# The order of ScalarE's and TensorE's work in the first batch, and where the next batch is normalised

### What is the reference?

```python
xn = _layernorm(x)                       # (x - mean) / sqrt(var + 1e-5)
# recurrence, per batch, along the tokens
i, f, g = xn @ Wi.T, xn @ Wf.T, xn @ Wg.T
gate = sigmoid(f)
v = silu(i) * (1.0 - gate)
o = scan(o[t] = gate[t] * o[t-1] + v[t])
o = o * rsqrt(mean(o * o) + 1e-5) * gnorm_w * g * sigmoid(g)
rec = o @ Wo.T
# experts
probs = softmax(xn @ w_router)           # 128 experts
topk_p, topk_idx = top_k(probs, 4)
topk_w = topk_p / (sum(topk_p) + 1e-8)
basis = silu(xn @ w_gate) * (xn @ w_up)  # (tokens, 8, 128)
p = amplitudes[..., 0]**2 + amplitudes[..., 1]**2
mix = p / (sum(p) + 1e-8)                # (128 experts, 8)
mixed = einsum(mix[topk_idx], basis)     # (tokens, 4, 128)
ffn = sum over the 4 of (mixed @ w_down) * topk_w * expert_scale[topk_idx]
shared = (silu(xn @ shared_w_gate) * (xn @ shared_w_up)) @ shared_w_down
out = x + rec + ffn + shared
```

### What does the change do?

Four things change.

- The first batch: ScalarE preloads the table set with silu instead of the one with exp, and takes tanh and both silus of the recurrence ahead of the exponentials of the router. VectorE does `recur` and `gate` right behind the first `rank`, then the other ranks, `sum_squares` and `shares`. TensorE's `square_sums(0)` stands between the two units of tile 0. The negation of the down weights on ScalarE and the DMA that adds to it come later.
- The next batch's x: its statistics are taken earlier; GpSimd computes only `rstd`, VectorE an `offset` (minus mean times rstd), and ScalarE writes `xn` as x times rstd plus offset. x of batch b + 2 is loaded at the end of batch b.
- The tiles: `mix_transpose(b, j)` stands behind the second unit of tile j + 1 or the projection of tile j - 1, and each projection one unit later. VectorE's residual and finish move behind the first half of the mix that follows.
- Ranks are split by tile, and GpSimd's gathers are put in another order around its two powers.

```diff
@@ -86,6 +86,7 @@
         mv = sb("mv", [P, NT, 2])
         vareps = sb("vareps", [P, NT])
         rstd = sb("rstd", [P, NT])
+        offset = sb("offset", [P, NT])
         xn = sb("xn", [P, NT, H])
         xT_hi = [sb(f"xT_hi{p}", [P, KC, T], fp32r) for p in range(2)]
         xT_lo = [sb(f"xT_lo{p}", [P, KC, T], fp32r) for p in range(2)]
@@ -171,6 +172,7 @@
         mv_ready = sem("mv_ready")
         moments_ready = sem("moments_ready")
         rstd_ready = sem("rstd_ready")
+        offset_ready = sem("offset_ready")
         xn_ready = sem("xn_ready")
         xt_ready = sem("xt_ready")
         xhi_ready = sem("xhi_ready")
@@ -235,7 +237,7 @@
         input_ps = [[gate_ps[0], gate_ps[1]]] + [[gate_ps[1], wide[1]]] * LAST
         outgate_ps = [[up_ps[0], up_ps[1]]] + [[up_ps[1], wide[0]]] * LAST
         shgate_ps = [[wide[1], wide[0]]] + [[gate_ps[1], wide[1]]] * LAST
-        shup_ps = [[proj, aux]] + [[up_ps[1], wide[0]]] * LAST
+        shup_ps = [[aux, proj]] + [[up_ps[1], wide[0]]] * LAST
         xt_ps = [[aux, proj]] + [wide] * LAST
         router_ps = [aux] + [wide[0]] * LAST
 
@@ -246,7 +248,7 @@
             return NT * b + k
 
         def rstd_at(b, k):
-            return k if b == 0 else 2 + (b - 1) + k
+            return k if b == 0 else 2 + b
 
         x_v = x.rearrange("b (j p) h -> b p j h", p=P)
         out_v = out.rearrange("b (j p) h -> b j p h", p=P)
@@ -271,10 +273,10 @@
             sp.wait_ge(mixw_steps, 6)
             sp.dma_start(table, mixw[:]).then_inc(table_stored, 16)
             for b in range(NB):
-                if 0 < b < LAST:
-                    sp.wait_ge(gated_ready, b * DC + 1)
-                    sp.dma_start(x_sb[(b + 1) % 2][:], x_v[b + 1]).then_inc(x_loaded[b + 1], 16)
                 for j in range(NT):
+                    if j == NT - 1 and b + 2 < NB:
+                        sp.wait_ge(resid_ready, b * NT + NT)
+                        sp.dma_start(x_sb[b % 2][:], x_v[b + 2]).then_inc(x_loaded[b + 2], 16)
                     sp.wait_ge(out_ready, b * NT + j + 1)
                     sp.dma_start(out_v[b, j], out_sb[j][:]).then_inc(out_stored[j], 16)
             for j in range(NT):
@@ -289,13 +291,9 @@
                                     pattern=[[-1, P]], channel_multiplier=1).then_inc(ident_ready, 1)
             pool.wait_ge(neghalf_ready, 1)
 
-            def normalise(b):
+            def whole_rstd(b):
                 pool.wait_ge(moments_ready, moments_at(b, 0))
                 nc.gpsimd.tensor_tensor(rstd[:], vareps[:], neghalf[:], ALU.pow).then_inc(rstd_ready, 1)
-                wait_apart(pool, rstd_ready, rstd_at(b, 1))
-                for j in range(NT):
-                    nc.gpsimd.tensor_scalar(xn[:, j], x_sb[b % 2][:, j], mv[:, j, 0:1], rstd[:, j:j + 1],
-                                            ALU.subtract, ALU.mult).then_inc(xn_ready, 1)
 
             def half_rstd(h):
                 pool.wait_ge(moments_ready, moments_at(0, h))
@@ -326,22 +324,23 @@
                 pool.wait_ge(rouneg2_ready, w - 1)
                 rou_rest(w)
             pool.wait_ge(table_stored, 16)
-            pick(0, 0)
-            pool.wait_ge(downneg_ready, 1)
-            nc.gpsimd.dma_start(down_lo[:], down_w, accum_op=ALU.add).then_inc(downlo_loaded, 16)
-            pick(0, 1)
-            pick(0, 2)
             for b in range(NB):
+                pick(b, 0)
+                pick(b, 1)
+                if b == 0:
+                    pool.wait_ge(downneg_ready, 1)
+                    nc.gpsimd.dma_start(down_lo[:], down_w, accum_op=ALU.add).then_inc(downlo_loaded, 16)
+                if b < LAST:
+                    whole_rstd(b + 1)
+                pick(b, 2)
+                if b > 0:
+                    pick(b, 3)
                 pool.wait_ge(meansq_ready, b + 1)
                 nc.gpsimd.tensor_tensor(rpow[:], meansq[:], neghalf[:], ALU.pow).then_inc(rpow_ready, 1)
                 wait_apart(pool, rpow_ready, b + 1)
                 nc.gpsimd.tensor_scalar(rscale[:], rpow[:], -0.5, 0.0, ALU.mult, ALU.add).then_inc(rscale_ready, 1)
-                if b < LAST:
-                    normalise(b + 1)
-                    if b == 0:
-                        pick(0, 3)
-                    for j in range(NT):
-                        pick(b + 1, j)
+                if b == 0:
+                    pick(0, 3)
 
         @block.scalar
         def _(sc):
@@ -349,7 +348,7 @@
             sc.dma_start(escale_sb[:], escale).then_inc(small_loaded[1], 16)
             sc.dma_start(gnorm_sb[:], gnorm).then_inc(small_loaded[2], 16)
             sc.dma_start(router_sb[:], router_w).then_inc(router_loaded, 16)
-            nc.scalar.preload_act_table_set("exp_and_others")
+            nc.scalar.preload_act_table_set("silu_and_others")
 
             def high(b, h):
                 sc.wait_ge(xt_ready, b * 2 + h + 1)
@@ -420,6 +419,12 @@
             def take_mixedT(b, j):
                 sc.wait_ge(mixedps_ready, b * NT + j + 1)
                 nc.scalar.activation(mixedT_hi[:], aux[:, 0:P], ACT.Copy).then_inc(mixedThi_ready, 1)
+
+            def normalise(b):
+                sc.wait_ge(offset_ready, b)
+                for j in range(NT):
+                    nc.scalar.activation(xn[:, j], x_sb[b % 2][:, j], ACT.Identity, bias=offset[:, j:j + 1],
+                                         scale=rstd[:, j:j + 1]).then_inc(xn_ready, 1)
 
             for b in range(NB):
                 if b == 0:
@@ -436,24 +441,25 @@
                     for d in range(DC):
                         forget(0, d)
                     take_logits(0)
-                    sc.wait_ge(downhi_loaded, 16)
-                    nc.scalar.activation(down_lo[:], down_hi[:].bitcast(fp32), ACT.Copy, scale=-1.0).then_inc(downneg_ready, 1)
+                    for d in range(DC):
+                        inputs(0, d)
+                        outgate(0, d)
                     for j in range(NT):
                         exps(0, j)
                     top_exps(0)
                     for d in range(DC):
-                        inputs(0, d)
-                        outgate(0, d)
+                        square(0, d)
                     for d in range(DC):
                         shared_act(0, d)
                     for d in range(DC):
-                        square(0, d)
+                        gated_high(0, d)
                     unit_act(0, 0, 0)
-                    for d in range(DC):
-                        gated_high(0, d)
+                    sc.wait_ge(downhi_loaded, 16)
+                    nc.scalar.activation(down_lo[:], down_hi[:].bitcast(fp32), ACT.Copy, scale=-1.0).then_inc(downneg_ready, 1)
+                    for d in range(DC):
+                        shared_high(0, d)
                     unit_act(0, 0, 1)
-                    for d in range(DC):
-                        shared_high(0, d)
+                    normalise(1)
                 else:
                     for d in range(DC):
                         for j in range(d * HT, (d + 1) * HT):
@@ -472,10 +478,12 @@
                     for d in range(DC):
                         shared_high(b, d)
                     unit_act(b, 0, 0)
+                    if b < LAST:
+                        normalise(b + 1)
                     unit_act(b, 0, 1)
                 unit_act(b, 1, 0)
+                unit_act(b, 1, 1)
                 take_mixedT(b, 0)
-                unit_act(b, 1, 1)
                 unit_act(b, 2, 0)
                 take_mixedT(b, 1)
                 if b < LAST:
@@ -507,10 +515,9 @@
                 dve.wait_ge(mv_ready, b * NT + js.stop)
                 nc.vector.tensor_scalar(vareps[:, js], mv[:, js, 1], LN_EPS, None, ALU.add).then_inc(moments_ready, 1)
 
-            def stats(b):
-                dve.wait_ge(x_loaded[b], 16)
-                tile_stats(b, slice(0, NT))
-                moments(b, slice(0, NT))
+            def normal_offset(b):
+                dve.wait_ge(rstd_ready, rstd_at(b, 0))
+                nc.vector.scalar_tensor_tensor(offset[:], mv[:, :, 0], -1.0, rstd[:], ALU.mult, ALU.mult).then_inc(offset_ready, 1)
 
             def half_norm(h):
                 dve.wait_ge(rstd_ready, rstd_at(0, h + 1))
@@ -543,9 +550,10 @@
                 dve.wait_ge(top8_ready, b * NT + NT)
                 nc.vector.tensor_scalar(negmax[:], top8[:, :, 0], -1.0, None, ALU.mult).then_inc(negmax_ready, 1)
 
-            def rank(b):
-                for j in range(NT):
-                    nc.vector.max_index(rank8[:, j], top8[:, j], logits[:, j]).then_inc(rank_ready, 1)
+            def rank(b, j):
+                nc.vector.max_index(rank8[:, j], top8[:, j], logits[:, j]).then_inc(rank_ready, 1)
+
+            def shift(b):
                 nc.vector.tensor_tensor(shifted[:], top8[:, :, 0:TOPK], top8[:, :, 0:1].to_broadcast([P, NT, TOPK]),
                                         ALU.subtract).then_inc(shifted_ready, 1)
 
@@ -684,34 +692,42 @@
```

(73 more changed lines are left out.)

### What did one profiled run look like?

The page is one execution under the profiler, slowest core; times in us unless marked ns, Lnnn a source line. Parts: engine busy times, 40 slices in busy tenths (PEclk is TensorE's granted clock), DMA queues, the critical chain, the costliest instruction groups (busy, mean ns, idle before and its releaser), DMA issues.

```text
span 208.0 us, 3150 instructions
## 1 busy us (share of the span) xinstructions
PE 199.4 (96%) x1072; PEld 169.1 (81%) x1072; DVE 160.8 (77%) x439; ACT 87.6 (42%) x174; POOL 101.6 (49%) x106
## 2 busy tenths in 40 slices
PE   7899979699999999999999999999999999999994
PEld 7699757488898888888889788888889878888883
DVE  2877489997787499987788599988868596887764
ACT  2494963114318764213316755123325865121120
POOL 1826877697102777792001778795000787740000
PEclk9999999799999999999999999999999999999999
DMA  4999990001101040000001030000000100000001
GB/s 123 385 408 258 210 164 5 5 0 27 28 2 54 5 104 3 3 3 25 25 1 54 5 103 3 3 4 25 0 25 30 28 3 3 5 5 25 0 25 52
DMA packets 9232, 11.62 MB, mean 56 GB/s; under 512 B 3200, under 2 KB 7424, under 8 KB 9216
## 3 DMA queue, kind: packets, MB, share of 16 engines
q0 software_dynamic: 3488, 5.77, 12.9%
q1 hardware_dynamic: 5152, 5.51, 8.0%
q10 hardware_dynamic: 576, 0.14, 0.3%
HBM read 9.32 MB, written 2.10 MB: 55 GB/s over the span
## 4 chain that ended last, share of the span: by engine, by line
PE 79%; DVE 7%; DMA 6%; ACT 3%; POOL 2%; issue 2%; DVEq 0%; POOLq 0%
PE gate_ps L856 20%; PE up_ps L856 20%; PE wide L775 12%; PE proj L782 9%; DMA down_hi<-down_w 5%; PE up_ps L775 4%; PE gate_ps L775 4%; PE wide L798 3%; PE up_ps L782 2%; DVE mixed L629 2%; DMA x_sb<-x 1%; PE wide L790 1%; POOL rou_hi L312 1%; PE aux L868 1%; PE aux L873 1%
## 5 line engine op out<-in xcount | busy, mean ns | idle before, releaser
L308 POOL DMA_INDIRECT picked<-mix_table,rank x64 | 66.3, 1037 | 69.9 <-DVE rank L548 51.8
L418 ACT ACTIVATE act<-gate_ps 128x512 f32<-128x512 f32 x32 | 19.1, 597 | 76.9 <-PE gate_ps L856 76.9
L629 DVE SCALAR_TENSOR_TENSOR mixed<-basis,coef,mixed 128x128 f32<-128x128 f32 x112 | 40.6, 363 | 4.0
L614 DVE TENSOR_TENSOR basis<-act,up_ps 128x512 f32<-128x512 f32 x32 | 21.9, 685 | 14.9 <-ACT act L418 14.8
L856 PE MATMUL gate_ps<-rou_hi,xT_hi 128*128 128x512 f32 x64 | 26.9, 421 | 1.7 <-DMA rou_lo<-routed_w 1.4
L856 PE MATMUL gate_ps<-rou_hi,xT_lo 128*128 128x512 f32 x64 | 25.9, 404 | 0.0
L856 PE MATMUL up_ps<-rou_hi,xT_lo 128*128 128x512 f32 x64 | 25.8, 404 | 0.0
L856 PE MATMUL gate_ps<-rou_lo,xT_hi 128*128 128x512 f32 x64 | 25.7, 401 | 0.0
L856 PE MATMUL up_ps<-rou_hi,xT_hi 128*128 128x512 f32 x64 | 25.6, 400 | 0.0
L856 PE MATMUL up_ps<-rou_lo,xT_hi 128*128 128x512 f32 x64 | 25.5, 398 | 0.0
L856 PEld LDWEIGHTS gate_ps<-rou_hi,xT_hi 128*128 128x128 f32 x64 | 12.2, 191 | 4.9 <-issue 2.3
(11 more groups left out here) (204 smaller groups left out, 466.8 us busy)
## 6 DMA issues: line engine op xcount, KB each, us to landing
rou_hi<-routed_w POOLq DMA_DIRECT2D x4, 512.0 KB, 7.5
rou_lo<-routed_w POOLq DMA_DIRECT2D x4, 512.0 KB, 9.9
out<-out_sb SPq DMA_DIRECT2D x16, 128.0 KB, 1.7
x_sb<-x SPq DMA_DIRECT2D x3, 512.0 KB, 6.5
picked<-mix_table,rank POOLq DMA_INDIRECT x64, 2.2
rec_st<-rec_w SPq DMA_DIRECT2D x3, 256.0 KB, 5.8
down_hi<-down_w POOLq DMA_DIRECT2D x1, 640.0 KB, 10.4
down_lo<-down_w POOLq DMA_DIRECT2D x1, 640.0 KB, 7.5
```

Source lines behind the costliest of these rows:

```text
L308: nc.gpsimd.indirect_dma_start(picked[:, j, e], None, table, bass.IndirectOffsetOnAxis(rank8[:, j, e:e + 1], 0)).then_inc(picked_loaded[j] ...
L418: nc.scalar.activation(act[u][:], gate_ps[u][:], ACT.Silu).then_inc(act_ready[u], 1)
L614: nc.vector.tensor_tensor(basis[u][:], act[u][:], up_ps[u][:], ALU.mult).then_inc(basis_ready[u], 1)
L629: nc.vector.scalar_tensor_tensor(m[:], basis[u][:, k * P:(k + 1) * P], c, m[:], ALU.mult, ALU.add).then_inc(mix_steps, 1)
```

### How fast was the old version?

| | before |
|---|---|
| time, median of 3 | 208.48 us (207.79 to 209.07) |
| profiled execution, its own time | 209.8 us |
| its span in the profile | 208.0 us |
| PE busy | 199.4 us (96%) |
| PEld busy | 169.1 us (81%) |
| DVE busy | 160.8 us (77%) |
| ACT busy | 87.6 us (42%) |
| POOL busy | 101.6 us (49%) |
| mean granted TensorE clock | 0.992 |

### What was predicted before the run?

TensorE was taken to bound the kernel, busy 199.4 of 208.0 us, with gains only in the first batch. Terms: -3.7 (wait and clock) + 1.0 (new stall) - 1.3 (time already waited) = -4.0, giving 204.5 us, range 202.8 to 206.6.

### Faster or slower?

The edit saved 1.1% of the run time.

The changed kernel took 206.56 us (median of 10 executions, 204.75 to 207.39), the kernel before, measured beside it, 208.72 us (207.79 to 209.98). The ratio is 0.9886, with a 95% interval of 0.9849 to 0.9924: faster by 1.1%, or 2.2 us.

What follows compares the result with a forecast made beforehand.

Steps and rivals of the forecast that it cites:

- The waits for the mean square (1.99 us) and behind it go: First batch, ahead of the first transposition: silus first bring the sum near 26, removing TensorE's 1.99 us wait.
- The 1.43 us for the low half of a routed weight stay: First batch: TensorE's 1.43 us wait is left, the weight's DMA issuing at about the same time; later down DMA may help.
- A new stall of about 1 us can appear ahead of tile 2, from ScalarE's normalisation: First batch: ScalarE normalises batch 1 before tile 1's first silu, waiting for the offset behind VectorE's low parts; +1.0 us.
- Most of the 1.7 us that the lower clock costs come back: Around the first wait, clock at 0.90 and 0.76 loses 1.7 us; most returns, 3.7 us together with the 1.99.
- The square sums fall into time already waited (1.3 us with a late basis), and the extra table load into ScalarE's idle time: First batch: square sums and a late basis (0.2 us) give about -1.3 us; the table load lies in ScalarE's idle time.
- In the later batches nothing that other engines save counts: Batches 1 to 3: TensorE hardly waits, so the gain must come from the first batch.
- The later transpositions: First batch: transposition a unit later, with earlier silus and sums, removes the 1.99 us and most clock loss, 3.7 us.
- The way to be slower, through x landing late and holding TensorE in batches 1 and 2: x of batch b + 2 late, TensorE held 2 us each: 210.5 us; slower by over 1% had chance 0.05.

### Why was the prediction right in its range, and where its steps missed?

The forecast was 204.5 us, a gain of 4.0, with a range of 202.8 to 206.6; the changed kernel took 206.56 us, a gain of 2.2 (ratio 0.9886, 0.9849 to 0.9924), 0.04 us inside the range's upper end. That the range held is luck: the change also brought about 0.8 us from a cause that the forecast did not have, a new tile (below), and without it the time would lie outside.

The main cause of the measured outcome is the first batch's order. In the kernel before, TensorE waited there 1.99 us for the mean square, which comes from VectorE's recurrence. VectorE had waited 2.54 us for the exponentials, which its list used ahead of the recurrence, and 1.02 us more for the silus, which stood behind the exponentials and a table load on ScalarE. With the silus first, the mean square is there at 32.31 and not 38.49 us. With this order, the old tile order and GpSimd writing `xn` of batches 2 and 3 the kernel took 204.01 us; with only the unused tile and nothing reordered it took 208.02 us. These two were timed together. So the first batch's order, with the normalisation of batch 1 on ScalarE behind it, is worth 4.0 us; the profiles show the difference ahead of the router of batch 1, which starts at 55.77 against 60.10 us. That holds for the first batch's moves as a bundle (silus, recurrence, ranks, square sums, the negation and DMA of the down weights, statistics and normalisation); the silus' place alone wasn't timed, and its part is argued from the timelines. The changed kernel shows only about 2.2 us in all, because its own lists take over half of that back, by runs that weren't timed side by side: with `normalise(1)` moved behind the first silu of tile 1 it took 204.45 us, 2.1 less than as changed, and with the old tile order as well 204.01 us, 2.6 less.

Of the time that the changed kernel gains, about 0.8 us are not the order's but a new tile's: 0.6 us in the two periods from router to router and 0.2 us behind the last router.

Point by point:

- *The waits for the mean square (1.99 us) and behind it go.* Right.
- *The 1.43 us for the low half of a routed weight stay.* Off by 0.7 us in the changed kernel's profiled execution: the second unit of tile 0, which needs that weight, starts at 28.75 us and in the kernel before at 29.46. But this varies by execution and not with the order: it starts at 28.68 to 28.85 us in five of the eight profiles and at 29.41 to 29.46 us in three, and both groups hold the old first batch and the new. Moving the down weights' DMA alone changed nothing (208.57 us, ratio 0.9989).
- *A new stall of about 1 us can appear ahead of tile 2, from ScalarE's normalisation.* The mechanism was right, the size was not: the stall measured 2.00 us. VectorE waits 1.14 us of it for the silu behind the normalisation, about what was forecast. The rest is VectorE's own list, its low parts and coefficients, which the forecast did not price: with the normalisation one place later 0.7 us is left.
- *Most of the 1.7 us that the lower clock costs come back.* This is the step that failed. The forecast had its own new stall in the sum and still let the clock stay up. Its 1.7 us were also more than there was to win in a usual execution: they were read from one that took 209.8 us, and of the 30 executions of the kernel before that were timed beside the experiments 13 had a mean clock of 0.997 or more, with a median 0.9 to 1.0 us below that of the others. In the profiled execution of the changed kernel it fell to 0.66 over 5 us, 1.7 us lost, right behind the new 2.0 us wait, and six of its ten executions show it in their mean clock and take about 1.3 us more than the rest. In three kernels whose profiles show no wait over 0.7 us between tile 0 and tile 2, all 12 executions had a mean clock of 0.999 or 1.000. The Trainium skill, page "TensorE: Matmul & The Clock Gate", section "HAM oscillation — how this bites in real kernels", tells how waits of TensorE for a DMA make the clock fall, so that the next products start cold. The trace agrees that a fall comes behind a wait, here one for VectorE: the products were 0.43 us apart soon after it and 0.23 before it. It doesn't come each time: with the new tile order alone in the kernel before, the profiled execution kept its clock through a wait of 1.83 us.
- *The square sums fall into time already waited (1.3 us with a late basis), and the extra table load into ScalarE's idle time.* Right for the square sums. They stood between 32.35 and 33.69 us, a wait of 0.23 us for VectorE's basis included; now they stand in the time that TensorE waited for the routed weight. With the normalisation one place later, an execution in which the weight came as late as before, the unit behind them started at 29.45 us, as in the kernel before without them (29.46), and 0.72 us of wait was left. For the table load the outcome was right and not the reason: there are two loads of 1.28 us, at 20.36 and 24.48, and ScalarE works almost without a pause from 16.86 to 30.6 us, but TensorE waits for nothing between 25.1 us and the stall ahead of tile 2. The Trainium skill, page "ScalarE: Activation LUTs", section "What ACT_TABLE_LOAD costs", gives about 1283 ns for the load and 1380 ns more for a drain. The first number is this trace's 1.28 us. The second isn't seen here: the last silu ends at 20.35 and the first exponential starts at 21.66, so the switch took 1.3 us in all.
- *In the later batches nothing that other engines save counts.* Right for the one part that was tried: with GpSimd or with ScalarE writing `xn` of batches 2 and 3 the kernel took 204.01 us.
- *What the forecast left out:* the change declares a new tile, and that alone makes TensorE faster. With only this tile, unused, the kernel before took 208.02 against 209.31 us (0.9928, 0.9897 to 0.9959), and the period of a batch went from 47.56 to 47.29 us. So a part of the gain, about 0.8 us by the periods, has nothing to do with the reordering.
- *The later transpositions.* The forecast had the order of the tiles as a part of what removes the wait. Alone, it changes nothing (209.28 against 209.03 us, ratio 1.0016): the wait only moves from the transposition to tile 2. With the early silus the old order does at least as well (204.01 us), as the projection then covers VectorE's lateness.
- *The way to be slower, through x landing late and holding TensorE in batches 1 and 2.* It didn't occur. VectorE's only waits for x in the changed kernel are 2.8 us for the first batch's, as before, and 0.5 us for the second's, in time that it had idled before.

Put together for the two profiled executions, as an estimate: 4.0 us forecast, less 1.0 for the longer stall, less 1.7 for the clock, plus 0.7 for the weight's arrival and 0.8 for the tile, makes 2.8 us; their spans differ by 3.1. Between the medians it is 2.2 us, as the profiled execution of the kernel before took 1.1 us more than its median.

### What carries over to other kernels?

When several engines run fixed lists, follow the late result back through all of them before moving the instruction that waits: here moving the transposition alone was worth nothing, and the first batch's lists, with the silus ahead of the exponentials, 4 us. When work is put into an idle stretch of another engine, look at what stands behind it in that engine's list and what it waits for itself; here 2 us of work with a 4 us wait in front held the next tile's silu. Time a change beside a version that has only its new buffers, or a change of placement is read as a gain of the reordering.

### What did the runs show of the hardware that wasn't expected?

- The place of tiles in SBUF changes TensorE's speed. This is inferred from two kernels in which no instruction differs, only one tile is more. One unused [128, 4] float tile ahead of `xn` and the transposed x took 0.27 us off each 47.56 us batch, with no wait of TensorE in either kernel. The lead grows evenly: of the kernel with the unused tile over the kernel before it goes from 0.82 us at 66.7 to 1.32 us at 159.2. The product-by-product difference of starts between the kernel before and the changed kernel with the old tile order, whose instructions on TensorE come in the same order in these batches, goes from 4.90 to 5.40 us between 60.9 and 158.7 us, without a jump, in products with shared and routed weights alike. Which of the tiles behind it matters, and which address is the good one, wasn't tried. The Trainium skill, page "SBUF — State Buffer", section "Operand start alignment", states the rule for a legal start, a multiple of the element size. Both placements are legal, and no run here shows what more makes one faster.
- Behind the same wait the clock falls in some executions and not in others. A wait of 2.0 us in the first batch was followed by the lower clock in part of the executions of one kernel: 6 of 10 of the changed kernel, at about 1.3 us each. Taking the longest wait down to 0.7 us also took away the spread: 204.2 to 204.56 us in four executions against 204.75 to 207.39 in ten.
- The arrival of the same loads differs by 0.7 us between executions (the negation of the down weights started at 18.86, 18.89 and 19.57 us), and in the old order the exponentials and the silus followed it on ScalarE.
